# Expert weights of blocks 2 to 4: requested behind their rows instead of ahead of all rows

## The diff under test

SyncE requests only the weights of blocks 0 and 1 ahead of the rows. Those of blocks 2, 3 and 4 are requested in the loop over the blocks, each pair behind the rows of its own block. Blocks 5 and on are as before. The buffers and all waits stay as they are.

```diff
                 sp.wait_ge(table_set, 1)
-                for n in range(WR):
+                for n in range(2):
                     e = sp.value_load(s["table"][0:1, 0, n:n + 1], min_val=0, max_val=E0 - 1)
                     sp.dma_start(ex_w1[:, n], w1_d[e]).then_inc(ex_w1_loaded[n], 16)
                     sp.dma_start(ex_w2[:, n], w2_d[e]).then_inc(ex_w2_loaded[n], 16)
...
                         sp.dma_start(ex_xt[:, i], xs[at]).then_inc(ex_x_loaded[i], 16)
-                        if m >= 0:
+                        if n >= 2:
                             sp.dma_start(ex_w1[:, i], w1_d[e]).then_inc(ex_w1_loaded[i], 16)
                             sp.dma_start(ex_w2[:, i], w2_d[e]).then_inc(ex_w2_loaded[i], 16)
```

## What the kernel has to compute

```python
h = _layernorm(x, axis=-1) * (1 + ca) + sa
x = x + ga * _L0_attn_ref(h, Wv, Wk, bk, Wq, bq, Wo)      # decayed linear attention
h = _layernorm(x, axis=-1) * (1 + cb) + sb
x = x + gb * _L0_ffn_ref(h, Wg, W1, b1, W2, b2)
...
def _L0_ffn_ref(x, Wg, W1, b1, W2, b2):                   # E=8, K=2, H=512
    probs = jax.nn.softmax(jnp.einsum('bsd,de->bse', x, Wg), axis=-1)
    topv, topi = jax.lax.top_k(probs, K)
    cw = topv / (jnp.sum(topv, axis=-1, keepdims=True) + 1e-09)
    we = jnp.sum(jax.nn.one_hot(topi, E, dtype=x.dtype) * cw[..., None], axis=-2)
    for e in range(E):
        h = jax.nn.relu(jnp.einsum('bsd,dh->bsh', x, W1[e]) + b1[e])
        y = y + we[..., e:e + 1] * (jnp.einsum('bsh,hd->bsd', h, W2[e]) + b2[e])
    return y
```

## The kernel as it stood

| what | value |
|---|---|
| measured time, median of 3 | 2590.32 us (2588.01 to 2593.62) |
| the profiled execution's own time | 2588.89 us |
| its span | 2587.2 us |
| TensorE (PE) busy | 2432.6 us, 94% |
| ScalarE (ACT) busy | 1498.9 us, 58% |
| VectorE (DVE) busy | 920.6 us, 36% |
| GpSimd (POOL) busy | 416.1 us, 16% |
| DMA over the span | 233.79 MB, mean 90 GB/s |
| first request of expert weights, last of the first five pairs | 265.82 us, 273.94 us |
| TensorE busy from 340 to 570 us, in the expert stage | 230.00 of 230.00 us, clock 1.00 |
| starts of the first and the last matmul of `up` | 288.9 us, 568.0 us |

### One profiled run, no edit

The page is one execution under the profiler, slowest core; times in us unless marked ns, Lnnn a source line. Parts: engine busy times, 40 slices in busy tenths (PEclk is TensorE's granted clock), DMA queues, the critical chain, the costliest instruction groups (busy, mean ns, idle before and its releaser), DMA issues.

```text
span 2587.2 us, 36298 instructions
## 1 busy us (share of the span) xinstructions
PE 2432.6 (94%) x13912; PEld 1474.6 (57%) x13912; DVE 920.6 (36%) x2014; ACT 1498.9 (58%) x2160; POOL 416.1 (16%) x442
## 2 busy tenths in 40 slices
PE   7997699997978879999999999999999999999999
PEld 5786588874556642222222222222236888888888
DVE  4777222226658862111210121021133333334332
ACT  2331122213446679999999999999994332332331
POOL 1245200007334421001000100010010000000000
PEclk9998799998989989999999999999999999999999
DMA  9922666643112353111411221011003000000000
GB/s 386 392 86 96 226 234 230 233 152 95 38 44 107 109 139 94 46 45 38 108 46 42 66 80 30 18 45 57 7 5 151 25 25 8 18 25 25 25 9 9
DMA packets 110848, 233.79 MB, mean 90 GB/s; under 512 B 17332, under 2 KB 55988, under 8 KB 107844
## 3 DMA queue, kind: packets, MB, share of 16 engines
q1 hardware_dynamic: 102228, 179.03, 21.5%
q10 hardware_dynamic: 2304, 35.65, 3.2%
q0 software_dynamic: 6144, 16.79, 2.0%
HBM read 133.89 MB, written 97.58 MB: 89 GB/s over the span
## 4 chain that ended last, share of the span: by engine, by line
PE 35%; ACT 25%; issue 7%; DVE 4%; POOL 2%; DVEq 0%; ACTq 0%; POOLq 0%
ACT pq_prob L1883 24%; PE pq_ps L1755 6%; PE pq_ps L1738 5%; PE pq_ps L1740 5%; PE pq_ps L1739 5%; PE pq_ps L1653 4%; PE pq_ps L1635 3%; PE pq_ps L1511 1%; POOL pq_prob L1487 1%; PE pq_ps L1557 1%; PE pq_ps L1713 1%; PE pq_ps L1764 1%; DVE pq_headsq L2011 0%; PE pq_ps L1580 0%; DVE pq_xh L1997 0%
## 5 line engine op out<-in xcount | busy, mean ns | idle before, releaser
L1883 ACT ACTIVATE pq_prob<-pq_ps 128x1024 f32<-128x1024 f32 (+3 forms) x1152 | 987.0, 1116 | 31.4 <-PE pq_ps L1635 25.5
L1653 PE MATMUL pq_ps<-pq_prob,s_vx 128*17 128x512 f32 (+3 forms) x4608 | 568.9, 566 | 11.6 <-POOL pq_prob L1487 9.5
L1635 PEld LDWEIGHTS pq_ps<-pq_qst,pq_kst 50*128 50x128 f32 x2304 | 207.8, 184 | 568.3 <-ACT pq_prob L1883 523.7
L1635 PE MATMUL pq_ps<-pq_qst,pq_kst 50*128 50x512 f32 (+3 forms) x2304 | 491.6, 466 | 17.0 <-ACT pq_prob L1883 13.2
L1487 POOL TENSOR_SCALAR_AFFINE_SELECT pq_prob<-pq_prob 128x512 f32<-128x512 f32 x128 | 86.6, 677 | 888.8 <-ACT pq_prob L1883 888.8
L2049 DVE RECIPROCAL pq_out_n<-pq_den 128x512 f32<-128x512 f32 x32 | 107.3, 3353 | 267.4 <-DMA pq_den<-den 267.3
L2043 DVE COPY pq_o_sb<-pq_ps 128x512 f32<-128x512 f32 x32 | 22.0, 687 | 506.5 <-PE pq_ps L1653 506.2
L1653 PEld LDWEIGHTS pq_ps<-pq_prob,s_vx 128*17 128x17 f32 x4608 | 76.5, 95 | 158.7 <-issue 127.2
L688 ACT ACTIVATE l_ex_hid<-l_ps,l_ex_w 128x256 f32<-128x256 f32 x78 | 32.8, 471 | 211.4 <-PE l_ps L561 211.4
L1915 ACT ACTIVATE f_ha<-pq_ps 128x512 f32<-128x512 f32 x96 | 57.4, 598 | 158.1 <-PE pq_ps L1740 157.9
L561 PE MATMUL l_ps<-l_ex_xT,l_ex_w 128*128 128x256 f32 x624 | 141.8, 380 | 0.3 <-ACT l_ex_xT L682 0.3
(11 more groups left out here) (327 smaller groups left out, 3611.6 us busy)
## 6 DMA issues: line engine op xcount, KB each, us to landing
xs<-l_zeros ACTq DMA_DIRECT2D x16, 2176.0 KB, 21.0
l_ex_w<-w2s SPq DMA_DIRECT2D x39, 640.0 KB, 5.7
l_ex_w<-in_w SPq DMA_DIRECT2D x39, 514.0 KB, 3.7
l_ex_xt<-xs SPq DMA_DIRECT2D x39, 256.0 KB, 2.7
xs<-l_ex_y SPq DMA_DIRECT2D x39, 256.0 KB, 2.2
kT<-pq_turned SPq DMA_DIRECT2D x8, 1024.0 KB, 4.2
qT<-pq_turned SPq DMA_DIRECT2D x8, 1024.0 KB, 4.2
pq_kst<-kT SPq DMA_DIRECT2D x64, 128.0 KB, 2.9
```

Of the source, the lines that this page charges most:

```text
L1635: last = nc.tensor.matmul(ps[:, 2 * pair_of[m] + a, q0:], kst[g % 2][64 * a:64 * a + 50, pair, kc * CH + j * P:kc * CH + (j + 1) * P], qst ...
L1653: last = nc.tensor.matmul(ps[32 * h:32 * h + VW, 6 + u % 2, q0:], vx[:, kc, j, (g * GH + h) * VW:(g * GH + h + 1) * VW], prob[:, n % RING, ...
L1883: nc.scalar.activation(prob[:, n % RING, 2 * pair:2 * pair + 2, q0:], ps[:, 2 * pair_of[m]:2 * pair_of[m] + 2, q0:], ACT.Exp).then_inc(exp ...
```

## Timing with the edit

New time over old: 0.9977, so close to no change.

The changed kernel takes 2583.53 us (median of 20 runs, 2580.09 to 2588.70) against 2589.30 us for the kernel before (20 runs, 2586.30 to 2593.62). The ratio is 0.9977, 95% interval 0.9971 to 0.9983: 5.8 us by the medians, 4.4 to 7.5 us by the interval. It is faster by 0.23%.

The account below looks back on a forecast made before the run. The prediction took TensorE's wait for block 0's rows, behind two DMA latencies, as what bounds the expert stage's start. TensorE would begin 5.7 us earlier; it counted 5.5 us, so 2584.8 us, range 2581.0 to 2589.0.

Parts of the forecast that it names:

- Both waits count: Start of layer 0's expert stage: weights ahead delay the last scatter's landing (279.58 us) and block 0's rows (TensorE at 286.63).
- latency is won, and not transfer time: Before the expert stage: three pairs are 8.2 us of transfer, more than the wait can give back; TensorE begins 5.7 us earlier.
- The estimate of 2.7 us for each of the two landings: Ahead of the expert stage: last scatter and block 0's rows each land in 2.7 us on a less full queue.
- The 1.1 us that the prediction kept from landing to request: Between the last scatter's landing and the request of rows: 1.1 us as before (279.58 to 280.67).
- The three terms together: Before the expert stage: scatter lands at 277.1, rows requested at 278.2, landed at 280.9 us; TensorE begins 5.7 us earlier.
- the late weights fit: In the expert stage: block 2's pair requested near 282 us, needed near 295; blocks 3 and 4 have 7 us more each.
- the shift passes through unchanged: From TensorE's start to the kernel's end: nothing in the stage absorbs the shift, later stages follow in order; 5.5 us counted.
- The prediction's strongest argument against itself: After TensorE's start: clock at half for three more groups of 16 matmuls loses 10.9 us, about 2595 us; chance of slower 0.05.

## Looking back

### Why the prediction was right in the sum, and where it was wrong

**The cause.** The changed kernel took 5.8 us less, 2583.5 us, mainly because TensorE starts the expert stage 4.9 us earlier. Its start there waits for two DMAs in a row: the last scatter into `xs`, then the rows of block 0. Five pairs of expert weights, 5.77 MB requested ahead of both, kept the DMA engines full and slowed each of them. With only two pairs ahead, the last scatter lands 2.5 to 2.9 us after its issue instead of 5.2 to 5.6, and the rows 2.8 to 2.9 us after their request instead of 5.2 to 6.0; TensorE starts 17.1 us after the block table (the table that names each block's expert) instead of 22.0 (means of two traces each). When the rows were requested some 5.5 us later (ten more reads of the table by SyncE ahead of them), with everything else as in the changed kernel, the start went to 22.5 us and the time to 2589.8 us, within noise that of the kernel before (ratio 1.0004, 0.9995 to 1.0013). That ties the measured 5.8 us to when TensorE starts. It is not all explained by it: 4.0 us of the gain stand at the end of the expert stage, which alone would lie below the measured interval of 4.4 to 7.5 us, and 2.4 us come in later stages.

**Both waits count, as the prediction had it.** It had the weights delay both the landing of the scatters and that of the rows. With the weights of blocks 2 to 4 requested behind the scatters but ahead of the rows, the scatters landed early (2.98 us), the rows took 6.67 us, and the kernel took 2591.2 us against 2588.5 us before; part of that loss is SyncE's own time for the requests, 5 us ahead of the rows. With three pairs ahead of everything the scatters landed late (5.61 us), the rows at once (2.90 us), and the start fell between the two kernels, at 19.7 us after the block table.

**That latency is won, and not transfer time, held; its size was 0.8 us off.** The three pairs are 8.2 us of transfer at 420 GB/s; the start gained only 4.9 us, since two latencies of a DMA and SyncE's reads of the table remain. The estimate of 2.7 us for each of the two landings was close: 2.5 to 2.9 us were measured. The 1.1 us that the prediction kept from landing to request was 1.5 us in both traces of the change. The three terms together were 0.8 us too small, and the start gained 4.9 us instead of the predicted 5.7. From 5.7 the prediction went to 5.5 us without saying why.

**That the late weights fit, held.** The prediction had the weights of blocks 2 to 4 land in time although they are requested later. Block 2's pair was requested at 284.35 us and used at 298.32; TensorE waited for no weights in the stage. The only new wait was one of 0.5 us for block 1's rows; one of 0.35 us for ScalarE, ahead of the first `up`, went away.

**That the shift passes through unchanged, didn't hold.** The prediction let the earlier start reach the end of the kernel as it is. This is the step that failed, in two places whose errors have opposite signs. First, from TensorE's start to the end of the stage the change needs 0.85 us more (290.56 against 289.71, means of two traces): besides the 0.5 us wait, the clock stayed at half for longer (5.2 and 5.4 us from TensorE's start, against 3.4 and 4.0), and the 16 matmuls of the first `up` took 4.98 and 5.04 us against 4.23 and 4.54 before. The prediction's strongest argument against itself was such a clock, at half for three more groups of 16 matmuls; it cost 0.6 us in the first `up` instead of the 10.9 us that was named. So the stage ends 4.0 us earlier, not 5.7: the start gained 0.8 us less than predicted and the stage gave 0.85 us back.

Second, the stages behind it, which the prediction passed over as a mere shift, took 2.4 us less (2.2 and 2.7 in the two pairs of traces). Most of that lies around two dips near the end of the softmax attention, where TensorE's clock falls to its lower level for a few us; they are in both traces before and in neither of the change. From the first matmul of the probabilities with the values (L1653) to the last one of the gated experts on f_pA (L1738) it is 1616.2 us in both traces before and 1614.4 and 1614.1 us with the change.

So the steps up to the stage's end gave 1.7 us too much and the last one left out 2.4 us, and they nearly cancel. That the sum came out close is luck in this part. By the traces it is 4.0 and 2.4, 6.4 us, inside the measured interval; the prediction counted 5.5.

**What stays open.** What decides whether these dips come. They don't hang on the weights' order as such: the changed kernel with ten more reads of the table had them, and its stages behind the expert stage took 2011.6 us, like the kernel before. Nor do they account for every such difference: the kernel with three pairs ahead had the dips and 1616.0 us in that same part, and yet only 2008.7 us in all behind the expert stage, for it was 2.0 us quicker between that stage and the attention (361.3 us against 363.3 before). That was not traced further. Nor do one or two traces of a kernel say how often it has the dips: the 20 runs of the change spread from 2580.1 to 2588.7 us, those of the kernel before from 2586.3 to 2593.6.

### What to carry to other kernels

Prefetches that nobody needs yet, requested ahead of a transfer that an idle engine waits for, delay it twice: the producer's last stores share the DMA engines with them, and the load queues behind them. Put ahead only as much as will have landed when the awaited stores are issued, and the rest behind the first loads; expect back the latencies that were stretched, not the transfer time that was moved. The stages behind the touched one can change their time as well, here by 2.4 us beside the 4.0 us won up to the end of the touched stage, and most of that lay around dips of TensorE's clock. So a gain of 0.2% shouldn't be put down to the touched stage until the trace has been cut there.

### What the runs showed of the hardware that was not expected

- A read of the table by SyncE costs about 0.55 us: with 12 of them between the scatters' landing and the first rows it was 7.01 us, with 2 in the changed kernel it was 1.52. Three pairs of requests with their reads kept SyncE busy for 5 us, from the scatters' landing at 274.45 us to the end of the last request at 279.53; that cost more than the 3.8 us by which the transfers stretched the rows' landing.
- The same last scatter landed 5.2 to 5.6 us after its issue with the DMA engines full, 2.5 to 3.0 us with SyncE's transfers ending at about that time, and 1.69 us with only one pair of weights requested ahead.
- After the idle time ahead of the expert stage TensorE's clock stayed at half for 3.4 and 4.0 us from its start in the traces before, and for 5.2 to 6.8 us in the six traces of the changed kernel and its variants.
- Two traces of one kernel agree within 0.45 us in the start, the stage and all that lies behind it (before: 22.09 and 21.97, 289.55 and 289.87, 2011.0 and 2011.3), though the block table itself came 2.9 us apart (264.54 and 261.68 us). The two dips of the clock, too, came in both traces of the kernel before and in neither of the change; with two traces each that is a sign, and no proof, that they go with the kernel.
- Behind one idle time of 1.9 us, at the same place of the program, the clock dropped in five traces and not in three. Where it dropped, the next 25 us of TensorE's work took 1.5 us longer (26.2 against 24.6).
